# A decoder layer with routed experts on one core: tile loads ahead of the last context load, the context's transpose by layout, copies moved in the drains, GpSimd out of the tail

## The diff under test

The context is also given transposed (`ctx_t`, laid out on the host) and loaded by a second DMA; TensorE's transpose of it falls away, and the copy out of PSUM halves. The last context load moves behind the first four tile loads. In the drains ScalarE's x2T copy moves ahead of the Gelus, and VectorE's logits copy moves one iteration ahead. The four early sets are mixed one tile earlier. For the four sets behind the last tile GpSimd has no work left: the root is ScalarE's Sqrt and VectorE's reciprocal, `last_norm` is VectorE's, and each set of the last three is centred right after it is mixed. (Declarations are left out.)

```diff
+            def deviation(self, act, n, k, at):
+
+                act.wait_ge(self.s_veps, n)
+                act.activation(self.veps[:, at:at + k], self.veps[:, at:at + k], ACT.Sqrt).then_inc(self.s_dev, 1)
+
+            def invert(self, dve, n, k, at):
+
+                dve.wait_ge(self.s_dev, n)
+                dve.reciprocal(self.rstd[:, at:at + k], self.veps[:, at:at + k]).then_inc(self.s_rstd, 1)
...
+            def load_ctx(n):
+                after(sp, s_cross, n - 1)
+                sp.dma_start(ctx_in[:, n % 2, :], ctx_kv[n]).then_inc(s_ctx[n % 2], 16)
+                sp.dma_start(ctxT_in[:, n % 2, :], ctx_t[n]).then_inc(s_ctx[n % 2], 16)
...
-                if t.has(-1):
-                    r = t.ring(-1)
-
-                    after(sp, s_cross, b - 2)
-                    sp.dma_start(ctx_in[:, r, :], ctx_kv[b - 1]).then_inc(s_ctx[r], 16)
+                if t.has(-1) and b < B:
+                    load_ctx(b - 1)
...
             for u in range(LEAD):
                 load(u)
+            load_ctx(B - 1)
...
-                    act.activation(x1ctxT[:, :, :].rearrange("p a b -> p (a b)"), turn_ps[:, 0:2 * N],
-                                   ACT.Copy).then_inc(s_x1ctxT_sb, 1)
+                    act.activation(x1T[:, :], turn_ps[:, 0:N], ACT.Copy).then_inc(s_x1T_sb, 1)
...
-                drain(b, 2)
                 if t.has(-3):
                     act.wait_ge(s_x2T, b - 2)
                     act.activation(x2T[:, t.ring(-3), :], turn_ps[:, 0:N], ACT.Copy).then_inc(s_x2T_sb, 1)
+                drain(b, 2)
...
-            for k in range(len(MIX_AT), len(SETS)):
+            act.activation(table[:, :], euler[:, :], ACT.Sqrt)
+            gate_first(FIRST_SETS - 1)
+            norm_f.deviation(act, FIRST_SETS, WIDE, (FIRST_SETS - 1) % Z_RING * WIDE)
+            norm_3.deviation(act, FIRST_SETS, WIDE, (FIRST_SETS - 1) % Z_RING * WIDE)
+            for k in range(FIRST_SETS, len(SETS)):
                 gate_first(k)
+            for norm in (norm_f, norm_3):
+                for k in range(FIRST_SETS, len(SETS)):
+                    norm.deviation(act, k + 1, WIDE, k % Z_RING * WIDE)
...
-            k = FIRST_SETS - 1
-            norm_f.root(pool, k + 1, WIDE, k % Z_RING * WIDE)
-            norm_3.root(pool, k + 1, WIDE, k % Z_RING * WIDE)
-            for k in range(FIRST_SETS, len(SETS)):
-                norm_f.root(pool, k + 1, WIDE, k % Z_RING * WIDE)
-            for k in range(FIRST_SETS, len(SETS)):
-                norm_3.root(pool, k + 1, WIDE, k % Z_RING * WIDE)
-                last_norm(k)
...
-                if t.has(-4):
+                if t.has(-4) and b <= B:
                     logits_copy(b - 4)
...
+                if b >= B:
+                    logits_copy(b - 3)
                 drain(b, 3)
...
                 if u == LATE:
-                    logits_copy(B - 1)
...
-                if u == LATE + 8:
+                if u == LATE + 14:
                     gate_pair(1)
...
             k = FIRST_SETS - 1
             mix(k)
             centre(k)
+            invert(norm_f, k)
             add_residual(k)
+            invert(norm_3, k)
             last_norm(k)
             for k in range(FIRST_SETS, len(SETS)):
                 mix(k)
-            for k in range(FIRST_SETS, len(SETS)):
                 centre(k)
             for k in range(FIRST_SETS, len(SETS)):
+                invert(norm_f, k)
                 add_residual(k)
+            for k in range(FIRST_SETS, len(SETS)):
+                invert(norm_3, k)
+                last_norm(k)
...
-                    pe.wait_ge(s_ctx[t.ring(-2)], 16 * (b // 2))
-                    pe.transpose(turn_ps[:, 0:N], x1[:, t.ring(-2), :], ident[:, :])
-                    ins = pe.transpose(turn_ps[:, N:2 * N], ctx_in[:, t.ring(-2), :], ident[:, :])
+                    ins = pe.transpose(turn_ps[:, 0:N], x1[:, t.ring(-2), :], ident[:, :])
...
-                    pe.matmul(small_ps, x1ctxT[:, 0, :], x1ctxT[:, 1, :], start=True, stop=True).then_inc(s_dots, 1)
+                    pe.wait_ge(s_ctx[t.ring(-2)], 32 * (b // 2))
+                    pe.matmul(small_ps, x1T[:, :], ctxT_in[:, t.ring(-2), :], start=True, stop=True).then_inc(s_dots, 1)
...
-MIX_AT = {0: 33, 1: 36, 2: 39, 3: 42}
+MIX_AT = {0: 32, 1: 35, 2: 38, 3: 41}
```

More of the change, by code:

```diff
@@ L98, in decoder_kernel @@
 def decoder_kernel(nc, x, ctx_kv, ln_gamma, ln_beta, w_qkv, w_out, b_out, gate_w, gate_b,
-                   w1, b1, w2, b2, ffn_g, ffn_b, rope, masks, route, out):
+                   w1, b1, w2, b2, ffn_g, ffn_b, rope, masks, route, ctx_t, out):
     with ExitStack() as stack:
@@ L153, in decoder_kernel @@
         hold = sb("hold", [128, 1])
+        table = sb("table", [128, 1])
         zeros = sb("zeros", [128, max(FULL) * W])
@@ L163, in decoder_kernel @@
         ctx_in = sb("ctx_in", [128, 2, D])
+        ctxT_in = sb("ctxT_in", [128, 2, N])
         xc = sb("xc", [128, 2, D])
@@ L180, in decoder_kernel @@
         x1 = sb("x1", [128, 2, D])
-        x1ctxT = sb("x1ctxT", [128, 2, N])
+        x1T = sb("x1T", [128, N])
         cdots = sb("cdots", [128, N])
@@ L237, in __init__ @@
                 self.s_rstd = sem(name + "_rstd_made")
+                self.s_dev = sem(name + "_deviation_made")
                 self.tiles_done = 0
@@ L310, in decoder_kernel @@
         s_probsT_sb = sem("probsT_copied")
-        s_x1ctxT_sb = sem("x1ctxT_copied")
+        s_x1T_sb = sem("x1T_copied")
         s_cexp = sem("cross_exp_made")
@@ L352, in decoder_kernel @@
         s_y3 = sem("ffn_residual_added")
-        s_res = sem("final_normalised_by_VectorE")
-        s_res_pool = sem("final_normalised_by_GpSimd")
+        s_res = sem("final_normalised")
         s_out = sem("out_stored")
@@ L442, in store @@
                 n0, n1 = SETS[k]
[L443 to L446, removed]
+                sp.wait_ge(s_res, k + 1)
                 sp.dma_start(out[n0:n1].rearrange("b p d -> p b d"), res[:, n0:n1, :]).then_inc(s_out, 16)
@@ L681, in shift @@
                                    ffnb_bc[:, :].unsqueeze(1).to_broadcast([128, n1 - n0, D]), ALU.add).then_inc(s_shifted, 1)
[L683 to L691, removed]
             def send(u):
@@ L1102, in add_residual @@
                 dve.wait_ge(s_z, k + 1)
-                if k - Z_RING >= FIRST_SETS:
-                    dve.wait_ge(s_res_pool, k - Z_RING - FIRST_SETS + 1)
                 for i in range(WIDE):
@@ L1153, in _, with invert @@
                         add_residual(k)
+            def invert(norm, k):
+                norm.invert(dve, k - len(MIX_AT) + 1, WIDE, k % Z_RING * WIDE)
             k = FIRST_SETS - 1
@@ L1188, in turned_copied @@
             def turned_copied(b):
-                after(pe, s_x1ctxT_sb, made(b - 1, B))
+                after(pe, s_x1T_sb, made(b - 1, B))
                 after(pe, s_xn, made(2 * (b + 3), 2 * B))
@@ L1369, in iteration @@
                 if t.has(-2):
-                    pe.wait_ge(s_x1ctxT_sb, b - 1)
+                    pe.wait_ge(s_x1T_sb, b - 1)
                     after(pe, s_y2, b - 2)
-                    pe.matmul(small_ps, x1ctxT[:, 0, :], x1ctxT[:, 1, :], start=True, stop=True).then_inc(s_dots, 1)
+                    pe.wait_ge(s_ctx[t.ring(-2)], 32 * (b // 2))
+                    pe.matmul(small_ps, x1T[:, :], ctxT_in[:, t.ring(-2), :], start=True, stop=True).then_inc(s_dots, 1)
                 if t.has(1):
@@ L1498 @@
     given = [(name, _np.ascontiguousarray(inputs[name])) for name in _INS] + list(shape_constants().items())
+    given.append(("ctx_t", _np.ascontiguousarray(_np.swapaxes(inputs["ctx_1024"], 1, 2))))
     for name, a in given:
```

## What the kernel has to compute

```python
# x, ctx: (16, 128, 128) f32; _L0_attn_ref: layernorm, 16 heads of 64 with rotation, softmax, output projection
# _L0_xattn_ref(q, k, v): causal softmax(q k^T / sqrt(128)) v
# _moe_forward: 8 experts 128 -> 512 -> 128, the two best by logits, gates by softmax over these two, then a layernorm
x = _layernorm(x + _L0_attn_ref(x, ...))
x = _layernorm(x + _L0_xattn_ref(x, ctx_1024, ctx_1024))
x = _layernorm(x + _L0_ffn_ref(x, ...))
return x
```

## Baseline

| what | value |
|---|---|
| time, median of 3 runs | 451.4 us (451.18 to 451.74) |
| the profiled execution: time, span | 453.11 us, 451.3 us |
| TensorE busy | 390.5 us, 87% of the span |
| TensorE busy from 40 to 290 us | 247.02 of 250.00 us, granted clock 1.00 |
| TensorE busy from 300 to 310 us | 4.03 of 10.00 us, granted clock 0.69 |
| TensorE busy from 310 to 350 us | 8.91, 7.44, 7.58, 8.65 of 10.00 us each |
| TensorE busy from 360 to 410 us | 47.51 of 50.00 us |
| behind 425 us: TensorE, VectorE, ScalarE, GpSimd busy | 0.00, 12.28, 2.07, 10.10 us |
| scatter to the expert slots, issue to landing | 2.3 us |

### Its profile

The page is one execution under the profiler, slowest core; times in us unless marked ns, Lnnn a source line. Parts: engine busy times, 40 slices in busy tenths (PEclk is TensorE's granted clock), DMA queues, the critical chain, the costliest instruction groups (busy, mean ns, idle before and its releaser), DMA issues.

```text
span 451.3 us, 10694 instructions
## 1 busy us (share of the span) xinstructions
PE 390.5 (87%) x3073; PEld 342.3 (76%) x3073; DVE 301.4 (67%) x1012; ACT 298.2 (66%) x1060; POOL 300.3 (67%) x386
## 2 busy tenths in 40 slices
PE   3899999999999999999999999957778997999100
PEld 1678888888888888888878887746778997999100
DVE  5676787897887888976889788651242342368780
ACT  5487767777767778687776876854675675788110
POOL 3886675676677666769897787570445577667543
PEclk9999999999999999999999999995998999999755
DMA  7999200000000000000000000016344765796301
GB/s 246 322 407 354 60 1 8 7 1 8 7 2 6 3 7 7 4 12 26 15 26 6 20 21 12 20 53 182 107 141 123 200 191 159 220 285 191 98 31 35
DMA packets 31708, 40.88 MB, mean 91 GB/s; under 512 B 4130, under 2 KB 20548, under 8 KB 31652
## 3 DMA queue, kind: packets, MB, share of 16 engines
q1 hardware_dynamic: 28960, 34.87, 25.6%
q0 software_dynamic: 2496, 5.25, 3.3%
q10 hardware_dynamic: 196, 0.08, 0.1%
HBM read 24.84 MB, written 15.34 MB: 89 GB/s over the span
## 4 chain that ended last, share of the span: by engine, by line
PE 68%; DVE 8%; ACT 6%; POOL 6%; issue 5%; DMA 3%; SPq 1%; ACTq 1%; POOLq 0%; DVEq 0%
PE ps L1232 13%; PE ps L1240 7%; PE ps L1296 7%; PE ps L1252 6%; PE ps L1308 6%; PE ps L1396 6%; PE ps L1206 5%; PE ps L1183 4%; PE ps L1185 4%; PE ps L1184 4%; ACT probs L531 3%; PE ps L1356 1%; PE ps L1286 1%; POOL x_slots L657 1%; DVE sums L860 1%
## 5 line engine op out<-in xcount | busy, mean ns | idle before, releaser
L531 ACT ACTIVATE probs<-ps,negmax 128x128 f32<-128x128 f32 x256 | 90.8, 380 | 5.9 <-DVE negmax L804 5.8
L1232 PE MATMUL ps<-rotT 64*128 64x128 f32 x512 | 73.9, 285 | 0.6 <-ACT rotT L548 0.5
L497 ACT ACTIVATE g_sb<-ps,vec_cols 128x128 f32<-128x128 f32 x184 | 57.5, 365 | 23.8 <-PE ps L1296 23.4
L1232 PEld LDWEIGHTS ps<-rotT 64*128 64x128 f32 x512 | 61.7, 187 | 13.6 <-issue 6.8
L697 POOL DMA_INDIRECT y_tokens<-y_out,y_to x46 | 45.3, 985 | 40.0 <-DVE y_out L952 36.3
L538 ACT ACTIVATE probsT<-ps 128x512 f32<-128x512 f32 x64 | 38.3, 599 | 48.5 <-PE ps L1240 48.5
L672 POOL TENSOR_TENSOR probs<-probs,rden 128x512 f32<-128x512 f32 x64 | 66.7, 1042 | 1.7 <-DVE rden L809 1.4
L667 POOL TENSOR_TENSOR rot<-rope_cos,rope_sin 128x256 f32<-128x256 f32 x64 | 46.5, 726 | 19.8 <-DVE rope_sin L799 19.3
L1296 PE MATMUL ps<-xT,w_in 128*128 128x128 f32 x368 | 58.6, 284 | 0.7 <-ACT g_sb L497 0.7
L1308 PE MATMUL ps<-w_sb,g_sb 128*128 x368 | 57.0, 279 | 2.5 <-DVE y_out L952 2.5
L531 ACT ACTIVATION_READ_ACCUMULATOR probs<-ps,negmax 128x1 f32 x256 | 56.3, 220 | 0.0
(11 more groups left out here) (131 smaller groups left out, 835.3 us busy)
## 6 DMA issues: line engine op xcount, KB each, us to landing
w_in<-in_L_ffn_w_dram SPq DMA_DIRECT2D x46, 256.0 KB, 2.9
x_slots<-zeros SPq DMA_DIRECT2D x8, 680.0 KB, 8.8
x_slots<-zeros SPq DMA_DIRECT2D x8, 408.0 KB, 8.2
x_in<-x_slots SPq DMA_DIRECT2D x46, 68.0 KB
y_pair<-y_tokens SPq DMA_DIRECT2D x8, 256.0 KB, 3.8
w_sb<-in_L_attn_w_qkv_dram SPq DMA_DIRECT2D x6, 256.0 KB, 4.6
ctx_in<-in_ctx_dram SPq DMA_DIRECT2D x16, 64.0 KB, 1.8
out_dram<-y_pair SPq DMA_DIRECT2D x8, 128.0 KB
```

The costliest lines, as they stand in the source:

```text
L497: ins = act.activation(g_sb[:, u % 2, f, :], h_ps[which][:, j * SLOTS:(j + 1) * SLOTS], ACT.Gelu, bias=vec_cols[:, bass.ds(e * FT + (2 + f ...
L531: e = act.activation(probs[:, t, h, :], score_ps[t % 2][:, h * N:(h + 1) * N], ACT.Exp, bias=negmax[:, t, h:h + 1], accum_out=den[:, t, h: ...
L1232: ins = pe.matmul(score_ps[t % 2][:, j * N:(j + 1) * N], rotT[rows_, r, 0, pair, :], rotT[rows_, r, 1, pair, :], start=True, stop=True)
```

## Forecast, written ahead of the run

TensorE, busy 99% from 40 us to the end of attention, was taken as the bound, with GpSimd ending last in the tail. Gains of 1.9 + 3 + 1.5 + 2.4 + 0.7 = 9.5 us gave 441.9 us, range 437.5 to 446.0.

## Timing with the edit

The kernel now needs 3.3% less time.

The changed kernel took 436.9 us (median of four runs, 433.9 to 437.7) against 451.3 us before: ratio 0.967, 95% interval 0.962 to 0.971. The profiled execution took 437.25 us with a span of 435.4 us, 15.9 us less than the span before.

A forecast was written before the change was run, and what follows sets the result against it.

The forecast's parts named there:

- The transposes of the context: TensorE's stream, once per batch: each transpose adds about 0.13 us, so dropping sixteen gains some 1.9 us.
- The earlier tile loads: Hand-over to the expert tiles: loads wait only for the scatter, start about 3 us sooner, and TensorE gains 3 us.
- The clock behind the gap: Hand-over to the expert tiles: a shorter gap may soften the drop of the granted clock to 0.69; nothing counted.
- The copies in the drains: Drains: TensorE's waits for the x2T and logits copies, about 0.5 us each in three iterations, 1.5 us after overlap.
- VectorE takes over the last norms: Tail: three last norms at 0.60 us and six short reciprocals on VectorE end about 442.2, 2.4 us gained.
- Mixing one tile earlier: Early sets: takes a GpSimd root from in front of the last send, 0.7 us gained.
- The danger: First set's pairs missing, ScalarE stalls some 2 us per set; with slow Sqrt switch, ends at 453 us; slower 0.03.
- The switch to Sqrt: Tail: a slow switch, together with the stalls for pairs, eats the whole gain; no size of its own.

## Looking back

### Why the prediction was wrong on the size and right on the direction

**What decided it: two copies in the drains and GpSimd's end.** With ScalarE's x2T copy and VectorE's logits copy put back into their old order the changed kernel took 443.8 us instead of 436.9: 6.9 of the 14.4 us gained, the largest part. With one late GpSimd memset it took 440.9 us: by the medians 4.0 us of the gain come from GpSimd being done early. Earlier tile loads, the dropped transposes and VectorE's share of the tail give the rest, by points of the traces, as no run put them back; a new stall takes some 3 us back. Lead below is how much earlier the changed kernel reaches a point than the kernel before.

**The transposes of the context.** Forecast: 0.13 us each on TensorE, 1.9 us in all. TensorE reached the turn of x1 in iteration 16 at 297.94 us instead of 299.86: 1.9 us. The step is right and its size nearly, but that the two numbers are the same is luck: 0.4 us of the lead were there at the first turn of x1 (52.44 against 52.85), before any transpose was saved. The fourteen iterations between gave 1.5 us, 0.11 each, in this and in five other traces; and sixteen of 0.13 are 2.1, not 1.9.

**The earlier tile loads.** Forecast: 3 us, as only the scatter holds them. The second tile was turned at 301.04 instead of 305.80 us, 2.8 us beyond the 1.9 already had. Right. The clock behind the gap, for which nothing was counted, was not better here: 0.50 from 305 to 310 us in both kernels, and at the bias add of the first tile the lead was 4.2 us.

**The copies in the drains.** Forecast: about 0.5 us each in three iterations, 1.5 us. This is the step that failed most: the mechanism was right, the term mis-sized, 1.5 us where putting both copies back cost 6.9. The size of a short wait was taken for all of them, and the slow matmuls behind the longest were left out. The kernel before had three waits for x2T of 0.63, 2.42 and 0.54 us and two for the logits of 0.98 and 0.78 us, 5.35 us together, and behind the longest TensorE ran four matmuls in 1.06 us instead of 0.61. The longest stood out for a visible reason: there ScalarE loads the Exp table, makes the Exp, loads the Gelu table, 1.28 us for each load, and makes four Gelus, all before the copy that TensorE wants. From the first tile to the thirteenth the lead grew by 8.3 us with the new order, by 4.4 us with x2T put back, by 5.2 us with the logits put back, and not at all with both put back. The two add to 7.0 us alone and 8.4 together; the half clock came behind a wait of 2.38 us with both put back, and not behind one of 1.95 us with x2T alone put back.

The Trainium skill, in "ScalarE: Activation LUTs", section "What ACT_TABLE_LOAD costs", gives about 1283 ns for the load and about 1380 ns more for a drain at every switch of set. The trace agrees on the first, 1.28 us, and not on the second: in the changed kernel a Gelu ended at 325.47, the load ran from 325.49, and the Exp began at 326.78, 0.01 us behind it.

**GpSimd's end.** Not in the forecast. The tail was followed to the last computed value and no further: VectorE takes over the last norms, 2.4 us gained. That part was right: from the landing of the last scatter to the last value it took 17.2 us (416.00 to 433.18) instead of 19.5 (425.16 to 444.61), 2.3 us less. But the span of the kernel before ended 6.7 us behind GpSimd's last instruction, more than 4 us of it without any engine or transfer at work, and the changed kernel's 2.2 us behind VectorE's. With a memset of one column on GpSimd at the end the 6.7 us were back, and the time rose by 4.0 us (in the traces the two distances differ by 4.5 us). What happens in the 6.7 us stays open.

**Mixing one tile earlier.** Forecast: 0.7 us gained, as a root leaves the front of the last send. In fact it costs: with the four sets mixed one tile later the changed kernel took 433.5 us, 3.3 us less. The intervals of the two times overlap slightly; in the traces, from tile 12 to the end, it is 2.6 to 4.0 us. The danger had been named, pairs not landed when ScalarE wants them, but as an unlikely side, and its size was taken as 2 us for each set. It came once, for the first set, as a wait of 4.23 us, followed by matmuls at 0.85 us per four instead of 0.45. The switch to Sqrt, the other half of that danger, is one load of 1.28 us at 410.76 us, over before the last scatter is issued at 413.78, and so no part of the tail behind it.

**The gates of the second group, six tiles later.** This move stands in the diff, and the forecast has no term for it. Before, VectorE stood 4.64 us behind tile 20 for GpSimd's exponential and TensorE 2.5 us for VectorE; the move frees 2.7 us there (lead 15.2 us at tile 24 instead of 12.5). It did not pay: with the gates put back early the changed kernel took 434.3 us, 2.6 us less. The intervals overlap; in the traces, from tile 12 to the end, it is 1.6 to 3.0 us. The pairs of the first set are asked for some 19 us behind the first load of the second group in both, so faster tiles only reach that wait sooner. Of the 3.75 us by which ScalarE waits longer in the changed kernel, though, only 1.3 us are that; 2.4 us are pairs that land later, and 1.4 us of lead was there at tile 12 in the kernel with the gates early, before the edit acts. What share the half clock behind the long wait has was not separated by a run.

**The sum.** The forecast lacked about 5 us for the copies and 4 us for GpSimd's end, and counted as a gain of 0.7 us what costs 3.3. The errors partly cancel, which is why the time lies only 5.0 us beside the forecast. The two later moves overlap, so their prices are not to be added. What the kernel takes with both of them undone was not tried.

### What to carry to other kernels

List every wait of the bottleneck engine in the stretch that a change touches and add them up; a short one multiplied by the number of iterations missed the one that mattered, which had a table switch in it (2.42 us against 0.5). Follow the end of the program to the end of the span, and ask which engine ended last, not only which value. Before a consumer is moved earlier, find what dates its data: here the queue of loads behind a scatter did, not the tiles, so earlier mixing, and in part faster tiles, bought a longer wait. And compare traces from a point just ahead of the edit: here the kernels already lay 4.0 to 6.9 us ahead at the first tile, in a stretch that no edit was made for.

### What the runs showed of the hardware that was not expected

The span ends 6.7 us behind GpSimd's last instruction, whether that is a normalisation (444.61 to 451.3 us) or a memset of 128x1 (432.30 to 439.0 us), and only 2.2 us behind VectorE's when GpSimd is done 18 us earlier (433.18 to 435.4 us).

ScalarE's wait of 4.23 us, which held TensorE for 3.6 us, was followed by a stretch at the 1.2 GHz level (granted clock 0.50 from 389 to 392 us, matmuls at 0.85 us per four instead of 0.45), so that 5.9 us of the lead were lost over three tiles. The wait of 2.42 us in the kernel before was followed by a stretch at that level too (0.50 from 338 to 341 us). A wait of 1.95 us at the same place, in the kernel with the x2T copy put back, was not: the granted clock stayed at 1.00 from 329 to 336 us, and the next groups of four matmuls took 0.67 and 0.61 us.

How long TensorE stays at the 1.2 GHz level behind the same gap differs from one trace to the next. Behind the hand-over to the tiles the mean granted clock from 305 to 310 us was 0.50 in the changed kernel and 1.00 with both copies put back, where the wait for the second tile was 1.38 us instead of 2.20; at the first tile the leads were 4.2 and 6.9 us.
